# A scan and dynamic-convolution kernel: ScalarE's order around the square of the inner image, eleven VectorE taps for halves 3 to 5, another order on TensorE

**Profiler page.** The page is one execution under the profiler, slowest core; times in us unless marked ns, Lnnn a source line. Parts: engine busy times, 40 slices in busy tenths (PEclk is TensorE's granted clock), DMA queues, the critical chain, the costliest instruction groups (busy, mean ns, idle before and its releaser), DMA issues. The chain is left out here.

```text
span 837.0 us, 15644 instructions
## 1 busy us (share of the span) xinstructions
PE 779.9 (93%) x5399; PEld 637.4 (76%) x5399; DVE 620.8 (74%) x1137; ACT 407.4 (49%) x497; POOL 467.8 (56%) x458
## 2 busy tenths in 40 slices
PE   5999999999999999999999988787899999999886
PEld 5999998999998999999999986544444444444332
DVE  4666666666665666667888878998799898989875
ACT  5591003777772000000000006379999999999871
POOL 2333333333333333336888884888889889898610
PEclk9999999999999999999999996989999999999999
DMA  6760000000000000000000002132233443433224
GB/s 145 158 176 0 0 0 1 1 0 0 0 0 2 0 0 0 0 0 2 0 0 0 0 0 50 44 83 57 53 79 82 93 106 85 103 78 82 60 69 102
DMA packets 61572, 35.81 MB, mean 43 GB/s; under 512 B 41504, under 2 KB 59488, under 8 KB 61536
## 3 DMA queue, kind: packets, MB, share of 16 engines
q1 hardware_dynamic: 61536, 35.36, 17.9%
HBM read 17.85 MB, written 9.37 MB: 33 GB/s over the span
## 5 line engine op out<-in xcount | busy, mean ns | idle before, releaser
L481 PE MATMUL psum<-line_hi,taps_hi 128*128 128x256 f32 x1270 | 202.9, 292 | 11.7 <-DVE taps_lo L377 8.4
L495 PE MATMUL psum<-line_lo,taps_hi 128*128 128x256 f32 x1270 | 202.5, 291 | 0.8 <-DVE line_lo L430 0.8
L489 PE MATMUL psum<-line_hi,taps_lo 128*128 128x256 f32 x1270 | 202.0, 291 | 0.0
L430 DVE SCALAR_TENSOR_TENSOR line_lo<-psum,rest 128x256 fp32r<-128x256 f32 x254 | 108.2, 426 | 123.7 <-POOL rest L262 115.4
L481 PEld LDWEIGHTS psum<-line_hi,taps_hi 128*128 128x128 f32 x1270 | 177.1, 192 | 12.8 <-issue 9.2
L495 PEld LDWEIGHTS psum<-line_lo,taps_hi 128*128 128x128 f32 x1270 | 176.4, 191 | 2.0 <-DVE line_lo L430 1.8
L262 POOL TENSOR_TENSOR rest<-x,line_hi 128x256 f32<-128x256 f32 x127 | 82.8, 652 | 168.3 <-DVE line_hi L421 168.3
L489 PEld LDWEIGHTS psum<-line_hi,taps_lo 128*128 128x128 f32 x1270 | 176.7, 191 | 0.0
L771 POOL TENSOR_TENSOR part<-part,prod 128x960 f32<-128x960 f32 (+2 forms) x64 | 145.2, 2269 | 18.5 <-ACT prod L838 11.3
L262 POOL TENSOR_TENSOR rest<-by_h,line_hi 128x256 f32<-128x256 f32 x127 | 91.5, 720 | 83.4 <-DVE line_hi L421 83.4
L314 ACT ACTIVATE by_h<-x (+1 forms) x128 | 85.7, 670 | 105.9 <-DVE x L410 104.2
(11 more groups left out here) (159 smaller groups left out, 761.6 us busy)
## 6 DMA issues: line engine op xcount, KB each, us to landing
stage<-in_x_dram SPq DMA_DIRECT2D x32, 256.0 KB, 4.1
rstd_wide<-rstd_dram SPq DMA_DIRECT2D x30, 256.0 KB, 5.4
out_dram<-x SPq DMA_DIRECT2D x28, 256.0 KB, 5.5
crossed<-x SPq DMA_DIRECT2D x16, 256.0 KB, 3.5
crossed<-x SPq DMA_DIRECT2D x16, 240.0 KB, 3.3
out_dram<-x SPq DMA_DIRECT2D x8, 128.0 KB, 2.5
rstd_dram<-rstd SPq DMA_DIRECT2D x15, 64.0 KB, 1.5
fc_in<-in_L_conv_w_fc_dram SPq DMA_DIRECT2D x2, 100.0 KB
```

The costliest lines, as they stand in the source:

```text
L430: dve.scalar_tensor_tensor(out=line_lo[:, (slot + 1) % SLOTS, :, part], in0=as_lines(line_ps[slot][:, 0:LINE]), scalar=0.0, in1=as_lines(r ...
L481: mm = pe.matmul(line_ps[slot][:, 0:LINE], taps_hi[:, s, d, :], line_hi[:, slot, :, d:d + WP], start=(d == 0), stop=(d == OFFSETS - 1))
L489: pe.matmul(line_ps[slot][:, 0:LINE], taps_lo[:, s, d, :], line_hi[:, slot, :, d:d + WP], start=False, stop=False, skip_group_check=True)
L495: mm = pe.matmul(line_ps[slot][:, 0:LINE], taps_hi[:, s, d, :], line_lo[:, slot, :, d:d + WP], start=False, stop=(d == OFFSETS - 1), skip_ ...
```

**Timings so far.**

| | before |
|---|---|
| time, median of 3 | 838.02 us (837.55 to 840.32) |
| time of the profiled execution | 838.94 us |
| its span | 837.0 us |
| mean granted TensorE clock | 0.976 |
| TensorE (PE) busy | 779.9 us, 93% |
| VectorE (DVE) busy | 620.8 us, 74% |
| ScalarE (ACT) busy | 407.4 us, 49% |
| GpSimd (POOL) busy | 467.8 us, 56% |

**Computes.**

```python
pooled = x.mean((2, 3))
hdn = _ln(pooled @ w_fc1.T, ln1_w, ln1_b, axis=-1)
dyn_w = (hdn @ w_fc2.T).reshape(b * c, 1, 5, 5)          # one 5x5 kernel per image and channel
out = depthwise_conv(x, dyn_w, pad=2)
u = out.mean(1, keepdims=True)
s2 = jnp.square(out - u).mean(1, keepdims=True)
out = (out - u) * lax.rsqrt(s2 + EPS)                     # over the channels, per pixel
out = ln2_w * out + ln2_b
out = jnp.einsum('bchw,oc->bohw', out, w_expand)          # 64 -> 256 channels
out = jax.nn.gelu(out, approximate=False)
gx = jnp.sqrt(jnp.sum(jnp.square(out), axis=(2, 3), keepdims=True))
nx = gx / (gx.mean(1, keepdims=True) + EPS)
out = g * (out * nx) + bt + out
out = jnp.einsum('bohw,co->bchw', out, w_shrink)          # 256 -> 64 channels
return out + x
```

**Change tried.** ScalarE squares the inner image at the head of the slot, ahead of the energy square of the unit before, and makes its first product (the base, which goes to `part`) only behind the first gelu; three products instead of two then stand between the third and the fourth gelu. For units 3, 4 and 5 the tap ("up", 3) goes from ScalarE and GpSimd to VectorE, which so has 11 taps, and the semaphore counts are computed by unit. TensorE puts piece 3 of the convolution ahead of the second expansion. The last four chunks are stored by two queues, one parity each on SyncE's and ScalarE's.

```diff
+EARLY, EARLY_TAP = (3, 4, 5,), ("up", 3)
+
+def dve_taps(u):
+    return DVE_TAPS[:-1] + [EARLY_TAP] + DVE_TAPS[-1:] if u in EARLY else DVE_TAPS
+
+def act_taps(u):
+    return [t for t in ACT_TAPS[u % 2] if u not in EARLY or t != EARLY_TAP]
+
+def taps_end(u):
+    return sum(len(dve_taps(i)) + 1 for i in range(u + 1))
+
+def prods_end(u):
+    return sum(len(act_taps(i)) for i in range(u + 1))
+
+def parts_end(u):
+    return sum(len(act_taps(i)) - 1 for i in range(u + 1))
...
+        def store_chunk(queue, u, c, p):
+            b, j = u // 2, ROWS * (u % 2) + CROWS * c
+            queue.wait_ge(finished, 2 * u + c + 1)
+            queue.dma_start(o[b, p][:, j:j + CROWS, :], x[C * p:C * p + C, b, j:j + CROWS, :]).then_inc(stored, 16)
...
             for u in range(LAST - 1, UNITS):
                 for c in range(2):
-                    store_chunk(u, c)
+                    store_chunk(sp, u, c, 0)
...
                     if u >= 1:
-                        act.wait_ge(part_step, PART_STEPS * (u - 1) + n)
+                        act.wait_ge(part_step, parts_end(u - 2) + min(n, len(act_taps(u - 1)) - 1))
...
             for s in SLOTS_RUN:
                 w, e, n = s - 1, s - 2, s - 3
+                if w in range(UNITS):
+                    square(w)
                 if n in range(UNITS):
                     add_squares(n, 1)
-                if w in range(UNITS):
-                    square(w)
-                if s + 1 < UNITS:
-                    product(s + 1, 0)
                 if w in range(UNITS):
                     square_mean(w)
                     root(w)
                 if n in range(UNITS) and n % 2 == 1:
                     root_energy(n // 2)
-                for i, between in enumerate(((1, 2), (), (3, 4), ())):
+                for i, between in enumerate(((0, 1), (), (2, 3, 4), ())):
                     if e in range(UNITS):
                         gelu(e, i // 2, i % 2)
                     if i == 1 and e in range(UNITS):
                         add_squares(e, 0)
                     for p in between:
-                        if s + 1 < UNITS:
+                        if s + 1 < UNITS and p < len(act_taps(s + 1)):
                             product(s + 1, p)
...
             root_energy(B - 1)
+            for u in range(LAST - 1, UNITS):
+                for c in range(2):
+                    store_chunk(act, u, c, 1)
...
                 at_v(1)
                 conv(2)
+                conv(3)
                 at_e(0, 1)
-                conv(3)
                 if n in range(UNITS) and n % 2 == 1:
                     respond(n // 2)
```

More of the change, by code:

```diff
@@ L555, in sem @@
             return ctx.enter_context(nc.semaphore(name))
-        N_DVE, N_ACT = len(DVE_TAPS) + 1, len(ACT_TAPS[0])
-        PART_STEPS = N_ACT - 1
+        PART_STEPS = len(ACT_TAPS[0]) - 1
         VAR_STEPS = 2
@@ L692, in resp_col @@
             return stat_ps[:, 2 * STAT_COLS:2 * STAT_COLS + 1] if b < B - 1 else psum[:, 3, 0:1]
+        o = out.rearrange("b c (j p) w -> b p c j w", p=2)
+        def store_chunk(queue, u, c, p):
+            b, j = u // 2, ROWS * (u % 2) + CROWS * c
+            queue.wait_ge(finished, 2 * u + c + 1)
+            queue.dma_start(o[b, p][:, j:j + CROWS, :], x[C * p:C * p + C, b, j:j + CROWS, :]).then_inc(stored, 16)
         block = ctx.enter_context(nc.Block())
@@ L697, in _ @@
         def _(sp):
-            o = out.rearrange("b c (j p) w -> b p c j w", p=2)
             def cross(u):
@@ L702, in cross @@
                 if u >= 2:
-                    sp.wait_ge(tap_step, N_DVE * (u - 1))
+                    sp.wait_ge(tap_step, taps_end(u - 2))
                 lo, hi = max(ROWS * h - 1, 0), min(ROWS * (h + 1) + 1, HP)
@@ L714, in store @@
                     sp.dma_start(o[b, p][:, j:j + ROWS, :], x[C * p:C * p + C, b, j:j + ROWS, :]).then_inc(stored, 16)
[L716 to L720, removed]
             def spread_rstd(u):
@@ L773, in add_product @@
             def add_product(u, n):
-                _, rows, cols, _ = place(u, *ACT_TAPS[u % 2][n])
-                pool.wait_ge(prod_ready, N_ACT * u + n + 1)
+                _, rows, cols, _ = place(u, *act_taps(u)[n])
+                pool.wait_ge(prod_ready, prods_end(u - 1) + n + 1)
                 if u + n > 1:
-                    pool.wait_ge(part_step, PART_STEPS * u + n - 1)
+                    pool.wait_ge(part_step, parts_end(u - 1) + n - 1)
                 add_part(u, rows, cols, prod[:, n - 1, rows, cols])
@@ L800, in make_spread @@
             def make_spread():
-                pool.wait_ge(tap_step, N_DVE * LAST)
+                pool.wait_ge(tap_step, taps_end(LAST - 1))
                 for k in range(SUBS):
@@ L811, in _ @@
                     norm(e)
-                for n in range(1, N_ACT):
+                for n in range(1, len(act_taps(s))):
                     add_product(s, n)
@@ L828, in product @@
             def product(u, n):
-                src, rows, cols, weight = place(u, *ACT_TAPS[u % 2][n])
+                src, rows, cols, weight = place(u, *act_taps(u)[n])
                 if n == 0:
                     if u > 1:
-                        act.wait_ge(tap_step, N_DVE * (u - 1))
+                        act.wait_ge(tap_step, taps_end(u - 2))
                     dst = part[:, u % 2, rows, cols]
@@ L840, in square @@
             def square(u):
-                act.wait_ge(tap_step, N_DVE * (u + 1))
+                act.wait_ge(tap_step, taps_end(u))
                 if u > 0:
@@ L952, in add_part @@
             def add_part(u):
-                dve.wait_ge(part_step, PART_STEPS * (u + 1))
-                dve.wait_ge(tap_step, N_DVE * u + N_DVE - 1)
+                dve.wait_ge(part_step, parts_end(u))
+                dve.wait_ge(tap_step, taps_end(u) - 1)
                 if u >= INNERS:
@@ L960, in take_tap @@
             def take_tap(u, i):
-                if i == N_DVE - 1:
+                if i == len(dve_taps(u)):
                     return add_part(u) if u > 0 else add_first_part()
-                src, rows, cols, weight = place(u, *DVE_TAPS[i])
+                src, rows, cols, weight = place(u, *dve_taps(u)[i])
                 if i == 0:
@@ L967, in take_tap @@
                 else:
-                    dve.wait_ge(tap_step, N_DVE * u + i)
+                    dve.wait_ge(tap_step, taps_end(u - 1) + i)
                 if u == 0:
@@ L981, in second_chunk @@
                                        weight, None, ALU.mult))
-                for i in range(N_DVE - 2):
+                for i in range(len(DVE_TAPS) - 1):
                     src, rows, cols, weight = place(0, *DVE_TAPS[i])
@@ L989, in add_first_part @@
             def add_first_part():
-                dve.wait_ge(part_step, PART_STEPS)
+                dve.wait_ge(part_step, parts_end(0))
                 dve.wait_ge(conv_done, 2)
-                dve.wait_ge(tap_step, N_DVE - 1)
+                dve.wait_ge(tap_step, taps_end(0) - 1)
                 second = inner[:, 0, CROWS:ROWS, :]
@@ L1118, in take @@
                     if s in range(UNITS):
-                        for i in range(taken[0], min(taken[0] + n, N_DVE)):
+                        for i in range(taken[0], min(taken[0] + n, len(dve_taps(s)) + 1)):
                             take_tap(s, i)
@@ L1139, in _ @@
                     respond(n // 2)
-                take(N_DVE)
+                take(len(DVE_TAPS) + 2)
             finish(LAST - 4, 0)
@@ L1198, in convolve @@
                     if u >= 2:
-                        pe.wait_ge(tap_step, N_DVE * (u - 1))
+                        pe.wait_ge(tap_step, taps_end(u - 2))
                         pe.wait_ge(xlo_ready, u - 1)
@@ L1238, in widen @@
                     pe.wait_ge(spread_made, SUBS)
-                    pe.wait_ge(tap_step, N_DVE * UNITS)
+                    pe.wait_ge(tap_step, taps_end(LAST))
                 for g in range(2):
@@ L1253, in expand @@
                 if e == FREE_CONV + 1:
-                    pe.wait_ge(tap_step, N_DVE * LAST)
+                    pe.wait_ge(tap_step, taps_end(LAST - 1))
                 if 0 < e <= FREE_CONV:
```

**Effect.** The edit hardly moved the run time (-0.19%).

| | before | after |
|---|---|---|
| time, median of 20 | 838.77 us | 836.53 us |
| ratio to before, with 95% interval | | 0.9981 (0.9973 to 0.999) |
| span of the profiled execution | 837.0 us | 834.4 us |
| mean granted TensorE clock | 0.976 | 0.977 |

The medians lie 2.2 us apart; the ratio says 0.19%, which is 1.6 us. The forecast was 4.3 us. Measured once more beside the experiments, the changed kernel stood at 838.04 us against 838.89 us, a ratio of 0.9989 (0.9978 to 1.0). Executions of the changed kernel lie between 835.79 and 839.28 us, and its profile is of a short one (836.14 us), that of before of one near the median (838.94 us).

The account below looks back on a forecast made before the run. ScalarE was taken as the limit in the second part's first halves, and a chain alternating between engines from the sixth slot. Terms 2.2 + 1.2 + 0.5 + 0.4 = 4.3 us off 838.0 gave 833.7 us, between 830.5 and 837.5.

Parts of the forecast that it names:

- early relief of ScalarE: Halves 3 to 5: one of ScalarE's five products goes to VectorE, about 1.03 us off each of three slots; 2.2 us counted.
- an earlier response: From the sixth slot: convolution piece ahead of the second expansion releases the response 0.4 us sooner, five slot pairs; 1.2 us.
- the last slot: Slot without products: the energy square fills ScalarE's 1.22 us wait for the statistics, VectorE's taps limit it too; 0.5 us.
- the stores: End of the kernel: two queues for the last stores, an estimated 0.4 us, from no row.
- the clock could move early: Early part, where TensorE's waits change: the clock could move; no size given.
- The rival of the prediction: Halves 3 to 5 and slots behind responses: square stalls about 0.5 us in eight slots, giving 842 us; slower: chance 0.08.

**Why the prediction was wrong.**

The forecast was 4.3 us, in four terms: 2.2 us by early relief of ScalarE, 1.2 us in the later slots by an earlier response, 0.5 us in the last slot, 0.4 us by the stores. Measured are 2.2 us by the medians and 1.6 us by the ratio (0.9981, 0.9973 to 0.999), and 0.9 us in a second comparison. The direction was right, the size was not. In what follows a slot is the stretch from one unit's mean square on ScalarE to the next; the first unit is unit 0, and slot 2 begins with the mean square of unit 1.

**Main cause of the outcome.** An earlier response shortens no slot, because the slot was held by two other ways that are about equally long: loosening either alone left it at 18.0 us, loosening both gave 17.87 us. The eight slots between the sixth mean square and the fourteenth, in which a quarter of the gain was expected, took 143.95 us after the change and 143.98 before. The product taken from ScalarE is seen as time won in one slot and not in two or three. What is left of the gain is made in two early slots, which fell from 35.60 to 33.25 us, and in the last stores, about 0.5 us; against that stand 1.03 us lost in the next two slots and 0.50 us at the end, where TensorE's clock was lower.

**The later slots: 1.2 us forecast, 0.03 us measured.** This step failed. The response did come sooner (VectorE waits 1.24 us for it instead of 1.64), but the slot stayed at 18.0 us. That VectorE waited less was taken for time won, without asking what else held the slot. Two things do. One is the way from the statistics over ScalarE (mean square, table load, root, table load, gelu, two products, gelu: about 7.7 us, from 658.24 us to TensorE's next expansion at 665.93) and TensorE's 10.3 us from there to the next statistics. The other is TensorE alone: 16.79 us of matmuls, and one uncovered gelu between the second and third expansion, which share the banks, since the moved convolution piece no longer stands there; it waits 1.21 us where the kernel before waits 0.61 and 0.45 us. With one product taken out of the first way the slot was 17.99 us; with the convolution piece put back it was 18.03 us; with both edits it was 17.87 us, and only then did it fall. It did not fall to the 17.6 us that was then expected: in every second slot ScalarE waited 0.62 us for VectorE's variance, so VectorE, the third engine, comes next.

The table loads, two in each slot, take 1.28 us each in the trace. The Trainium skill, in "ScalarE: Activation LUTs", section "What ACT_TABLE_LOAD costs", gives about 1283 ns for the load and about 1380 ns more for a drain. The first figure agrees; of the second the timeline shows nothing here, as the load starts at 658.53 us, behind a mean square that ended at 658.52, and the root starts at 659.83.

**The early relief: 2.2 us forecast, 1.3 us measured.** It was mis-sized, and its mechanism only half right. The forecast counted one product of 1.03 us for about two slots out of three. A product taken from ScalarE is time won only where nothing else fills the hole. With the taps alone the two early slots took 35.58 us instead of 35.60, because ScalarE then waited 0.84 us in the first of them for the expansion that its fourth gelu needs, and the kernel was slower, by a ratio of 1.0017 (1.0005 to 1.0029). In slot 2, at full clock in all four kernels, the time was 17.02 us before, 16.97 with the taps alone, 16.62 with the orders alone and 15.59 with both: there the product is won, 1.03 us, once the base product stands between the first two gelus. In slot 3 it is not: ScalarE waits 1.05 us for the fourth expansion (0.33 us with ten taps and both orders), and the slot took 17.66 us with the tap moved and 17.62 us without, in the kernel with ten taps and both orders, at the same clock of 0.90 (18.58 us before, at 0.91). The rest of the 2.35 us, about 1.3 us, is thus the new orders' doing, which the prediction had not counted.

In slot 4 1.38 us of the gain were lost. TensorE ran at half clock for longer (0.50 from 592 to 596 us, 0.62 before), and ScalarE waited 2.26 and 1.54 us for it, 0.52 and 0.35 us before at the same two places. The same came again in a second profile of the same kernel, with 0.66 from 590 to 600 us both times. That the clock could move early was said in the prediction, but it was given no price. Its price is as large as the gain: from the mean square of unit 1 to that of unit 5 the changed kernel took 71.80 us, and the order of before took 73.12 us in one execution and 71.60 us in another (the kernel with only its last stores changed), in which the clock did not fall in slot 4.

The Trainium skill, in "TensorE: Matmul & The Clock Gate", section "HAM oscillation — how this bites in real kernels", tells of a kernel in which waits for a DMA between groups of matmuls drop the clock, so that each group starts slowly. This trace agrees in kind: a group started slowly behind idle times of 1.22 and 1.36 us with 1.7 us of matmuls between them, and in the kernel before behind one of 2.20 us.

**The last slot: 0.5 us forecast, 0.5 us lost.** ScalarE's wait of 1.22 us for the last-but-one statistics went, as forecast, and that slot, 17.76 us before, took 17.44. But behind it TensorE waited 4.20 us for the last square and then ran eight expansions in 3.69 us, beginning at half clock, against 2.92 us before and 1.99 us with the convolution piece put back, where the window had full clock. From the fourteenth unit's mean square to the last response it is 53.94 us, 53.44 before. With the two orders alone changed, and so the same instructions in this stretch, it was 53.10 us, although the wait was 4.19 us there: the gain of this term was 0.3 us in that execution. The granted clock between the last two mean squares was 0.99 there and 0.88 after the change.

**The stores: 0.4 us forecast, about 0.5 us measured.** From the last response to the end it is 14.26 us after, 14.87 before, and 14.45 with the stores alone. The term was an estimate from no row, so that it came out is luck.

**TensorE's order, counted as a gain, was none in the later slots.** With it alone undone the kernel stood at a ratio of 0.9972 to before, the changed kernel beside it at 0.9989. The intervals (0.9959 to 0.9985 and 0.9978 to 1.0) overlap a little, so that it cost something is likely and not certain; that it gave nothing in the later slots is shown.

**The rival of the prediction**, that the earlier square would wait for VectorE's longer halves, did not come in the changed kernel: ScalarE's square has no wait in units 2 to 14. It came as soon as TensorE's order was undone: the square of unit 4 then waited 1.71 us for the inner image, and slot 4 took 20.26 us at a clock of 0.83 from 590 to 600 us, where the kernel before took 19.18 at the same clock. With the taps alone the late inner image cost TensorE a wait of 1.03 us. In the changed kernel the first response comes 6.25 us behind the mean square of unit 3 and with TensorE's order undone 8.97 us (VectorE waits 0.97 and 3.69 us for it). So in this one slot the order that gave nothing later on leaves VectorE time for its eleventh tap.

**What stays open.** Ten taps in place of eleven, with all the rest of the change, cost 0.2 us in the medians and 1.6 us in the profiles, but the profile with ten taps holds a fall of the clock in slot 2 that the others have not; the share of the taps in the time is not settled. Nor is it shown what made the clock fall in one execution and not in another with the same instructions, or what the longer executions of the changed kernel look like.

**What to carry to other kernels.**

A shorter wait on one engine is a gain only if it is on the way that sets the slot: add up every closed way around the slot, also that of one engine with its own uncovered waits, and expect nothing from loosening one of two that are equal. When work leaves an engine, look at what its next instruction waits for; here the product became a wait of 0.84 us until the order was changed too, and in the next slot a wait of 1.05 us even then. And moving work ahead of a wait can join two short waits into a long one: here 0.61 and 0.45 us became 1.21 us, and nothing was won.

**What the runs showed of the hardware.**

The same instructions took 17.88 and 19.18 us for one slot in two executions, with a granted clock of 1.00 and 0.83 from 590 to 600 us. That is more than most parts of this change are worth, so a stretch of one profile can be compared only together with its clock; the eight slots at full clock agree within 0.06 us in three kernels that have the old order.
